# First attention weights and first tiles made under the stage in front, in a graph-transformer layer with routed experts

## What was changed

1. `first_layer_phase` gets the buffers that the first weights need (`gat`), in place of buffers of its own that it is done with; in its last two pairs of tiles VectorE and ScalarE make the first two weight matrices of head 0, and SyncE loads their inputs. `gat1_phase` starts with them.
2. `gat1_phase` no longer loops over heads with a hardware loop; all 40 tiles are written out. In its last head SyncE loads the projection's first pair of tiles, into the space of head 0 of h.
3. `gat2_project_phase` spreads its ten maxima over an earlier part of the block, turns them on TensorE three products earlier, and makes the first weight matrix of the second layer before its end.
4. Six matrix products whose results nothing reads are put on TensorE: three before it waits for the counts of the routing, two and one among the first turns of the experts.

```diff
@@ first_layer_phase
+            sp.wait_ge(maxed, H1 * NT)
+            sp.wait_ge(copied, NT)
+            sp.dma_start(gat.rows[0][:, 0, :], alT_dram[H1, :].partition_broadcast(128)).then_inc(gat.rows_loaded[0], 16)
+            for t in range(2):
+                sp.wait_ge(c_stores[t], 16 * (NT // 2))
+            sp.wait_ge(mask_stores[0], 16 * (NT // 2))
+            for t in range(2):
+                rows_dma(sp, gat.cnt[t], c_dram[t, :, :].rearrange("p (t d) -> p t d", d=P), gat.c_loaded[t])
             sp.wait_ge(m_copied, 3)
             sp.dma_start(mT_dram, mT).then_inc(m_stored, 16)
             sp.wait_ge(m_stored, 16)
+            sp.dma_start(gat.rows[0][:, 1, :], mT_dram[0, :].partition_broadcast(128)).then_inc(gat.rows_loaded[0], 16)
...
+            def logits(t):
+                step(dve.tensor_tensor(gat.u, al[:, :, 0:1].to_broadcast([P, NT, P]),
+                                       gat.rows[0][0:P, 0:1, t * P:(t + 1) * P].to_broadcast([P, NT, P]), ALU.add))
+                step(dve.scalar_tensor_tensor(gat.u, gat.u, SLOPE, gat.u, ALU.mult, ALU.max))
+
+            def scores(t):
+                dve.tensor_tensor(gat.e[t], gat.u, gat.rows[0][0:P, 1:2, t * P:(t + 1) * P].to_broadcast([P, NT, P]),
+                                  ALU.subtract).then_inc(gat.e_ready, 1)
+
+            def weights(t):
+                dve.wait_ge(gat.exp_done, t + 1)
+                dve.wait_ge(gat.c_loaded[t], 32)
+                dve.tensor_tensor(gat.wt[t], gat.e[t], gat.cnt[t], ALU.mult).then_inc(gat.w_ready, 1)
+
             for n in range(PAIRS):
                 hd, i = n // HT, n % HT
                 tile_of(n, c11, p2_done, 0, 0, Y2)
                 some_largest(n, 0)
+                if n == PAIRS - 1:
+                    dve.wait_ge(gat.e_ready, 1)
+                    logits(1)
+                    scores(1)
                 tile_of(n, c22, p5_done, 1, 1, Y5)
                 dve.wait_ge(c22, n + 1)
                 tile_of(n, c21, p4_done, 1, 0, Y4)
                 some_largest(n, 1)
+                if n == PAIRS - 2:
+                    for b in range(2):
+                        dve.wait_ge(mask_stores[b], 16 * (NT // 2))
+                    dve.wait_ge(al_kept, 1)
+                    dve.wait_ge(gat.rows_loaded[0], 32)
+                    logits(0)
+                if n == PAIRS - 1:
+                    weights(0)
                 tile_of(n, c12, p3_done, 0, 1, Y5)
+                if n == PAIRS - 2:
+                    scores(0)
+                if n == PAIRS - 1:
+                    weights(1)
...
@@ gat1_phase
-        def heads(eng, body):
-
-            body(0, 0, True, False)
-            with eng.Fori(0, H1 // 2 - 1) as i:
-                body(i * 2 + 1, 1, False, False)
-                body(i * 2 + 2, 0, False, False)
-            body(H1 - 1, 1, False, True)
+        def heads(body):
+
+            for hd in range(H1):
+                body(hd, hd % 2, hd == 0, hd == H1 - 1)
...
-                for t in range(NT):
-                    sp.wait_ge(w_ready, hd * NT + (t + 1))
+                for t in range(2 if first else 0, NT):
+                    sp.wait_ge(w_ready, hd * NT + (t - 1))
                     rows_dma(sp, cnt[t % 2], c_dram[t, :, :].rearrange("p (t d) -> p t d", d=P), c_loaded[t % 2])
...
+                    if last and t in (6, 7):
+                        sp.wait_ge(stored[t - 6], (H1 - 1) * HT16 + 16)
+                        sp.dma_start(first_pair[:, t - 6, :], h1T_dram[t - 6, :, :]).then_inc(first_loaded, 16)
...
-            for t in range(2):
-                scores(0, t, 0)
-                weights(0, t)
-
...
@@ gat2_project_phase
-            load_pair(0)
             load_pair(1)
...
-            tile_of(1, c22, p5_done, 1, 1, X[1], C(1, 1, 1), 0)
-            tile_of(0, c12, p3_done, 0, 1, X[0], C(0, 0, 1), 0)
+            c22_of(1)
             dve.wait_ge(row_loaded, 16)
             dve.wait_ge(mask_loaded, 32 * NT)
             largest(0)
...
+            c12_of(0)
+            for t in (1, 2):
+                largest(t)
+            c22_of(2)
+            for t in (3, 4, 5):
+                largest(t)
+            c12_of(1)
+            for t in (6, 7):
+                largest(t)
+            c22_of(3)
+            for t in (8, 9):
+                largest(t)
...
+            dve.wait_ge(rows_loaded, 16)
+            step(dve.tensor_tensor(u, al2[:, :, 0:1].to_broadcast([P, NT, P]),
+                                   rows_t[0:P, 0:P].unsqueeze(1).to_broadcast([P, NT, P]), ALU.add))
+            step(dve.scalar_tensor_tensor(u, u, SLOPE, u, ALU.mult, ALU.max))
+            c22_of(4)
+            dve.wait_ge(m_loaded, 16)
+            dve.tensor_tensor(e0, u, rows_m[0:P, 0:P].unsqueeze(1).to_broadcast([P, NT, P]), ALU.subtract
+                              ).then_inc(e_ready, 1)
+            c12_of(3)
+            dve.wait_ge(exp_done, 1)
+            dve.wait_ge(c_loaded, 32)
+            dve.tensor_tensor(wt0, e0, cnt0, ALU.mult).then_inc(w_ready, 1)
+            c12_of(4)
...
-            for n in range(HT - 1):
+            for n in range(HT):
                 third(n)
+                if n == HT - 3:
+                    pe.wait_ge(copied, 3)
+                    pe.wait_ge(m_ready, 1)
+                    for j in range(3):
+                        for t in range(width[j]):
+                            last = pe.transpose(T[j][0:1, t, :], m[:, 4 * j + t:4 * j + t + 1], ident[0:P, 0:P])
+                        last.then_inc(m_turned, 1)
                 if n + 2 < HT:
                     fifth(n + 2)
...
@@ gat2_route_phase
-            dve.wait_ge(rows_loaded, 16)
-            scores(0)
             scores(1)
-            weights(0)
...
+            pe.wait_ge(y_added, y_total(len(UNITS)))
+            for _ in range(3):
+                pe.matmul(YB[0][:], ones[:], h2[:, 0, 0:384], start=True, stop=True)
             pe.wait_ge(cum_ready, 1)
-            pe.wait_ge(y_added, y_total(len(UNITS)))
...
@@ expert_phase
             find(0)
+            for _ in range(2):
+                pe.matmul(PY[1][:], ident[:], b2s[:, 0:384], start=True, stop=True)
             find(1)
             for n in range(len(UNITS)):
                 bias(n)
+            pe.wait_ge(b_added, 6)
+            pe.matmul(PY[1][:], ident[:], b2s[:, 0:384], start=True, stop=True)
             turn_x(0)
-            pe.wait_ge(b_added, 6)
```

More of the change, by code:

```diff
@@ L79, in __call__, with __init__ @@
         self.eng.wait_ge(self.sem, self.i * self.per + (self.base + self.j))
+class FirstWeights:
+    def __init__(self, cx, wide, rest):
+        square = lambda a: a.rearrange("p (t d) -> p t d", d=P)
+        self.rows = [wide[:, 0:2 * N].rearrange("p (r n) -> p r n", n=N)]
+        self.cnt = [square(wide[0:P, (2 + b) * N:(3 + b) * N]) for b in range(2)]
+        self.u = square(wide[0:P, 4 * N:5 * N])
+        self.e = [square(rest[0:P, b * N:(b + 1) * N]) for b in range(2)]
+        self.wt = [square(rest[0:P, (2 + b) * N:(3 + b) * N]) for b in range(2)]
+        self.e_ready, self.exp_done, self.w_ready = (cx.sem("gat1_" + s) for s in ("e_ready", "exp_done", "w_ready"))
+        self.rows_loaded = [cx.sem(f"gat1_rows_loaded{b}") for b in range(2)]
+        self.c_loaded = [cx.sem(f"gat1_c_loaded{b}") for b in range(2)]
 class Ctx:
@@ L851, in first_layer_phase @@
     with ExitStack() as st:
-        w = [sb(nc, st, f"gnn_w1_{b}", [128, KD, C1]) for b in range(2)]
+        wide, rest = space
+        w = [rest[:, 0:KD * C1].rearrange("p (k n) -> p k n", n=C1), sb(nc, st, "gnn_w1_1", [128, KD, C1])[:]]
         S1, S2, S4 = (sb(nc, st, f"first_S{i}", [128, HK, TOK]) for i in (1, 2, 4))
[L854 to L857, removed]
+        WT = [[rest[:, KD * C1 + i * HK * HC:KD * C1 + (i + 1) * HK * HC].rearrange("p (k n) -> p k n", n=HC)
+               for i in range(3)],
+              [sb(nc, st, f"first_W1{i}", [128, HK, HC])[:] for i in (1, 2, 4)]]
+        ct = [wide[0:P, b * N:(b + 1) * N] for b in range(2)]
+        co = [wide[0:P, (2 + b) * N:(3 + b) * N].rearrange("p (t d) -> p t d", d=P) for b in range(2)]
+        mk = [wide[0:P, 4 * N + b * (N // 2):4 * N + (b + 1) * (N // 2)].bitcast(BF16) for b in range(2)]
         junk = sb(nc, st, "mask_junk", [P, N])
         alT, mT = junk[0:J, :], junk[0:H1, :]
-        rows = h[:, H1 - 1, :, :].rearrange("p t c -> p (t c)")[:, 0:H1 * N].rearrange("p (h n) -> p h n", n=N)
+        rows = h[H1 - 1][:].rearrange("p t c -> p (t c)")[:, 0:H1 * N].rearrange("p (h n) -> p h n", n=N)
         large = sb(nc, st, "mask_large", [P, 1])
@@ L908, in _ @@
             pool.memset(large[:], BIG).then_inc(consts, 1)
-            pool.memset(h[:, 0:H1 - 1, :, C1:C1 + 1], 1.0)
+            for hd in range(H1 - 1):
+                pool.memset(h[hd][:, :, C1:C1 + 1], 1.0)
             for t in range(NT):
@@ L958, in largest @@
                     dve.wait_ge(maxed, i)
```

(70 more changed lines are left out.)

127 lines of the change are left out of this document (59 added, 68 removed).

## What the kernel has to compute

```python
def _gat_layer(x, src, dst, W, a_src, a_dst, bias, concat):
    h = (x @ W).reshape(N, H, C)
    al_s = jnp.einsum('nhc,hc->nh', h, a_src)
    al_d = jnp.einsum('nhc,hc->nh', h, a_dst)
    e = jax.nn.leaky_relu(al_s[src] + al_d[dst], NEG_SLOPE)
    m = jax.ops.segment_max(e, dst, num_segments=N)
    ex = jnp.exp(e - m[dst])
    denom = jax.ops.segment_sum(ex, dst, num_segments=N)
    alpha = ex / (denom[dst] + 1e-16)
    out = jax.ops.segment_sum(h[src] * alpha[:, :, None], dst, num_segments=N)
    out = out.reshape(N, H * C) if concat else out.mean(axis=1)
    return out + bias
...
    h = jax.nn.elu(_gat_layer(x, src, dst, W1, att_src1, att_dst1, b1, concat=True))    # 4 heads of 512
    out = _gat_layer(h, src, dst, W2, att_src2, att_dst2, b2, concat=False)             # 1 head of 768
...
x = x + gnn(layernorm(x)) + mixer(layernorm(x))
x = x + experts(layernorm(x))      # top 2 of 4 groups, top 2 of 8 experts in each
```

## The kernel as it stood

| | before |
|---|---|
| median of 3 runs | 2126.8 us (2122.75 to 2128.13) |
| profiled execution, its own time | 2124.75 us |
| span of its profile | 2123.0 us |
| TensorE (PE) busy | 1987.4 us, 94% |
| VectorE (DVE) busy | 1170.1 us, 55% |
| ScalarE (ACT) busy | 447.3 us, 21% |
| GpSimd (POOL) busy | 192.3 us, 9% |
| mean granted TensorE clock | 0.97 |
| DMA | 282.79 MB, mean 133 GB/s |

### Its profile

The page is one execution under the profiler, slowest core; times in us unless marked ns, Lnnn a source line. Parts: engine busy times, 40 slices in busy tenths (PEclk is TensorE's granted clock), DMA queues, the critical chain, the costliest instruction groups (busy, mean ns, idle before and its releaser), DMA issues. The chain is left out here.

```text
span 2123.0 us, 32341 instructions
## 1 busy us (share of the span) xinstructions
PE 1987.4 (94%) x9921; PEld 1466.9 (69%) x9922; DVE 1170.1 (55%) x2548; ACT 447.3 (21%) x822; POOL 192.3 (9%) x179
## 2 busy tenths in 40 slices
PE   4999899999989996999999799979987999999998
PEld 3666566666648885888888655536655777777776
DVE  6666346662566653888888542165864333433343
ACT  3222212222012311222222100003421222222222
POOL 0000000000000000000000000010001323333232
PEclk9999999998999998999999999989996999999999
DMA  7000220003543524532433244532325888899654
GB/s 257 17 19 16 91 106 19 20 20 102 200 147 119 160 75 134 184 120 88 136 97 93 88 152 152 185 96 86 126 64 209 253 247 234 241 286 285 189 132 83
DMA packets 81193, 282.79 MB, mean 133 GB/s; under 512 B 11690, under 2 KB 32226, under 8 KB 71491
## 3 DMA queue, kind: packets, MB, share of 16 engines
q1 hardware_dynamic: 59282, 211.66, 29.9%
q0 software_dynamic: 14848, 56.18, 11.0%
q10 hardware_dynamic: 6960, 13.62, 1.8%
HBM read 217.43 MB, written 63.99 MB: 133 GB/s over the span
## 5 line engine op out<-in xcount | busy, mean ns | idle before, releaser
L1344 PE MATMUL gat_Z<-h,gat_wt 125*125 125x256 f32 (+1 forms) x1600 | 354.6, 380 | 18.1 <-DVE gat_wt L1260 18.1
L1344 PEld LDWEIGHTS gat_Z<-h,gat_wt 125*125 125x125 f32 x1600 | 297.3, 188 | 64.0 <-DVE gat_wt L1260 18.5
L746 PE MATMUL mix_G<-mix_w,xnT 128*125 128x384 f32 x720 | 243.0, 488 | 0.0
L746 PEld LDWEIGHTS mix_G<-mix_w,xnT 128*125 128x125 f32 x720 | 133.2, 189 | 85.2 <-issue 2.7
L2108 PE MATMUL gat_Z<-h,gat_wt 125*125 125x384 f32 (+1 forms) x400 | 135.5, 496 | 13.1 <-DVE gat_wt L1847 13.1
L2348 DVE TENSOR_SCALAR ex_idS<-ex_ids 128x1 int32 x52 | 8.0, 153 | 211.2 <-DMA out_rows<-ex_y,ex_idS 211.2
L2108 PEld LDWEIGHTS gat_Z<-h,gat_wt 125*125 125x125 f32 x400 | 75.0, 191 | 66.8 <-DVE gat_wt L1847 13.8
L2435 PE MATMUL ex_PH<-ex_xT,w_and_experts 128*128 128x128 f32 x936 | 113.3, 281 | 1.7 <-issue 0.7
L2435 PE MATMUL ex_PH<-ex_xT,ex_w 128*128 128x128 f32 x936 | 111.0, 277 | 0.5 <-issue 0.3
L2435 PEld LDWEIGHTS ex_PH<-ex_xT,w_and_experts 128*128 128x128 f32 x936 | 108.7, 195 | 2.7 <-issue 2.6
L2445 PE MATMUL ex_PY<-w_and_experts,ex_hT 128*128 128x384 f32 x312 | 107.3, 494 | 1.5 <-ACT ex_hT L2382 1.4
(11 more groups left out here) (351 smaller groups left out, 2943.8 us busy)
## 6 DMA issues: line engine op xcount, KB each, us to landing
w_and_experts<-in_L_ffn_W SPq DMA_DIRECT2D x32, 1152.0 KB
ex_w<-in_L_ffn_W SPq DMA_DIRECT2D x32, 1152.0 KB, 8.7
gat_cnt<-c_dram SPq DMA_DIRECT2D x50, 546.9 KB
h1T_dram<-gat_oT ACTq DMA_DIRECT2D x40, 250.0 KB
gat2p_hT<-h1T_dram SPq DMA_DIRECT2D x10, 1000.0 KB, 5.7
mix_w<-in_L_mix_qkv_w SPq DMA_DIRECT2D x6, 1152.0 KB, 12.3
ct_dram<-mix_count_out SPq DMA_DIRECT2D x40, 157.0 KB, 2.1
mix_w_slice<-in_L_gnn_W SPq DMA_DIRECT2D x6, 1024.0 KB, 11.6
```

Of the source, the lines that this page charges most:

```text
L746: last = pe.matmul(G[c][:], xnT[:, k, t * P:(t + 1) * P], w[:, k, c, :], start=(k == 0), stop=(k == KD - 1))
L1344: last = pe.matmul(Z[b][j][:], wt[b][:, s, :], h[0:P, bass.ds(hd, 1), s, j * HC:(j + 1) * HC + j], start=(s == 0), stop=(s == NT - 1))
```

## On the chip

The kernel now needs 1.8% less time.

| | before | changed |
|---|---|---|
| median | 2126.85 us (4 runs, 2122.75 to 2128.13) | 2087.32 us (4 runs, 2085.63 to 2091.52) |
| ratio | | 0.982, 95% interval 0.98 to 0.984 |
| profiled execution, its own time | 2124.75 us | 2086.34 us |
| span of its profile | 2123.0 us | 2084.6 us |
| mean granted TensorE clock | 0.97 | 0.977 |

A forecast was written before the change was run, and what follows sets the result against it. TensorE was taken to set the time around the change. Savings of 15, 5.5 and 12.5 us at three block starts and 1.5 us from extra products sum to about 34 us: 2093 us, between 2084 and 2105.

The forecast's parts named there:

- First passage: Start of the first layer's aggregation: wait of 18.1 us down to 4.5, most of 2 us of clock; 15 us saved.
- Second passage: Start of the projection block, 10.3 us wait for transposed tiles: 6.5 us saved, some given back, about 5.5.
- Third passage: Start of the second layer's routing: 13.1 us wait shrinks to 1.5, plus 2 of clock, minus about 1; 12.5 us saved.
- Products without readers: Before the experts: extra products may hold the clock, so TensorE's short products run faster; 1.5 us, maybe nothing.
- The rival to slower: Unrolled head loop, 40 tiles: instruction fetch at 1.1 us each costs 44 us, ending at 2136 us; slower 0.03.

## Afterwards

### Why the prediction was right in its sum, and which of its steps missed

The forecast was that the kernel would get about 34 us faster, to 2093 us, since the long waits of TensorE at three block starts go. It took 2087.3 us, inside the range of 2084 to 2105. The mechanism held. That the sum came out so close is in part luck: for the three waits and the clock behind them it had 15 + 5.5 + 12.5 = 33 us, and putting them back one by one cost 11.4 + 7.0 + 14.6 = 33.0 us, so one term too large and two too small cancelled.

**The main cause.** The gain is the three waits. With the first layer's first weights, the projection's first pair of tiles and the second layer's first weight matrix all made inside their blocks again, and everything else of the change kept, the kernel took 2122.44 us against 2121.44 us for the kernel before (ratio 1.0004, 0.9991 to 1.0016). Putting back one at a time cost 11.4, 7.0 and 14.6 us against a neighbour of 2087.94 us on the same chip (the changed kernel without its six extra products): 33.0 us, where the kernel before stood 34.1 us above that neighbour (2122.06 us). They add up within the noise, and each wait of TensorE came back with its kernel: 18.3, 11.4 and 12.7 us, for 3.3, 3.4 and 1.1 us in the changed trace.

**First passage: mis-sized.** The forecast was 15 us: 18.1 us of wait down to 4.5, and most of 2 us of clock. It was 11.4 us. Both terms were wrong. First, the aggregation's first product started 12.1 us earlier, not 13.5, as VectorE has little room there: three operations of 1.46 us for the second tile's logits stand ahead of a sum that TensorE's last product of the stage waits for. That product started 2.1 us later than before (825.57 against 823.49 us), and the block's end then waited for the second weight product as well. Second, the clock was not won back: TensorE stood still for 1.9 us and again for 3.3 us, the clock fell during the product between them (2.15 us, 1.46 us before), and the aggregation's first 80 products took 20.33 us (19.44 us before). Three more traces with both matrices made ahead had 19.23 to 19.73 us, two with both inside the block 19.34 and 19.18 us. With only one of the two weight matrices made ahead and the second inside the block, the one wait left was 2.4 us, the clock stayed at 1.00 and the 80 products took 17.54 us; their end came 4 to 6 us earlier than in the four traces with both ahead. That kernel took 2080.95 us, 40.5 us less than the kernel before in its comparison; the changed one took 39.5 us less in its own, so whole runs don't resolve the difference.

**Second passage: right, a little small.** 5.5 us forecast, 7.0 us by undoing it, 6.4 us between the traces. VectorE's sums of the projection's weights (3.37 us each) did move towards the path, but TensorE's third set of products came at 1216.64 us with no wait in front.

**Third passage: right in wait and clock, wrong in what it took off.** For the wait and the clock the forecast had 11.5 + 2 us; putting the weights back cost 14.6 us: 11.6 us of wait (12.7 against 1.1 us), and 3 us of clock (16.11 against 13.15 us for the first 40 products; granted clock 0.66 against 1.00). From this it took about 1 us, as the first maximum now stands ahead of a tile's sum that TensorE needs. That sum did hold TensorE up (2.08 us, before at most 0.74 us), but other waits in the stretch went: from the transposes of h to the end of the projection's last product it was 52.3 us, 52.5 us before. So nothing was lost there.

**Products without readers: too large, and not resolved in whole runs.** 1.5 us forecast for the six products whose results nothing reads. They raise the clock for the routing's counts (0.77 against 0.50; in one trace of six they did not) and for the experts' first products (4.28 against 6.33 us), but the next transposes wait 2.28 us for gathered rows, so about 0.8 us was left at that point. Without them the kernel took 2087.94 us, 34.1 us less than the kernel before in its comparison, where the changed one took 39.5 us less in its own; the intervals of the ratios overlap (0.982 to 0.9878, 0.98 to 0.984).

**The rival to slower did not come.** The forecast gave the written-out head loop a way to cost 44 us. An aggregation step takes 9.09 us from transposes to transposes before (871.45 to 880.54 us) and 9.08 us after (860.25 to 869.33 us), and from the first transposes of the block to the last it is 348.9 us in both traces. With the first weights put back and the loop still written out, its first transposes stood within 0.3 us of before.

**What lies beyond the forecast.** The comparison of the changed kernel with the one before showed 39.5 us, the sum was 34. By their two traces 31.7 us lie ahead of the first product of the experts; the other 6.7 us lie in the experts' stretch, whose code the change hardly touches. Part of that can be spread between comparisons: the kernel before had a median of 2126.85 us in this one and 2122.06 and 2121.44 us in the two others. The experts' stretch was the longest in the one trace of the kernel before (502.5 us against 495.8 to 499.5 us in the seven others, the kernel with all three passages inside among them, which took as long as the kernel before). Whether some of this is real stays open.

### What to carry to other kernels

Where stages are closed blocks, look at what the first instruction of each block waits for, and make that under the stage in front: here three such waits were worth 11, 7 and 15 us of 2122, and they added up. Hoist only what the first product needs: the second set of weights, made ahead as well, delayed the last product of the stage and the block's end, and came with a lower clock, 4 to 6 us in all by the traces. Judge products that only keep TensorE busy by what the next step waits for: here faster products ran into a DMA.

### What the runs showed of the hardware that I had not expected

- A short wait went with a loss of clock in four traces, and a longer one at the same place did not. Behind a wait of 1.9 to 2.1 us the next product, 1.46 us before, took 2.15 us in the changed kernel and 2.75 to 2.91 us in three others, and the clock was at 0.50 before their second wait (3.3 us) began. With one wait of 2.4 us it was 1.00 throughout. In the kernel before TensorE stood still from 824.9 us, and the clock was 1.00 up to 829. Neither the number nor the length of the waits sorts these cases; what does is open.
- The granted clock can be whole over a stretch without work: from 829 to 830 us, in which TensorE did nothing, it was 1.00 in two of these traces and 0.50 in the two others, and the first 10 us of products from 831 us on had 0.83 in those two, 0.83 and 0.72 in the others.
- The same work behind the same kind of wait met another clock from kernel to kernel: the last logits of the routing, 12 small products behind a wait of 0.95 us for ScalarE, ran at 0.50 and took 2.73 us in the changed kernel and in the five with at most one passage put back or one matrix less ahead. They took 1.50 us before, where the stretch had 0.96, and 1.62 us with all three passages inside. That is over 1 us on the path that no part of the change was aimed at.
